# Patch arrays of 128 instead of 112 rows, and three weight evictions on ScalarE

**Trace summary.** One profiled execution on the slowest core, in us unless ns is written; L12 is line 12 of the kernel. 1 busy time (PEld: TensorE's weight loads), 2 busy tenths in 40 slices (PEclk: granted clock), 3 DMA queues, 4 the chain that ended last, 5 costly groups with the idle time before them and its releaser, 6 DMA issues.

```text
span 579.5 us, 12279 instructions
## 1 busy us (share of the span) xinstructions
PE 511.0 (88%) x4030; PEld 422.1 (73%) x4031; DVE 352.7 (61%) x1121; ACT 298.7 (52%) x734; POOL 153.9 (27%) x125
## 2 busy tenths in 40 slices
PE   2899979989888899999988989999999999999930
PEld 2899844545456677777655879999999999999930
DVE  1978955757466877777559845545682555544523
ACT  0045145566665555564430246776766676776610
POOL 0030211212010000000000026555555555556430
PEclk9999979999999999999999999999999999999985
DMA  8996000000000000000692012332223322223329
GB/s 236 280 270 200 1 1 0 1 1 2 0 1 3 2 21 23 23 23 21 252 429 90 1 36 42 44 52 42 41 44 42 48 45 43 41 41 43 41 23 300
DMA packets 30106, 41.23 MB, mean 71 GB/s; under 512 B 6038, under 2 KB 25788, under 8 KB 29612
## 3 DMA queue, kind: packets, MB, share of 16 engines
q1 hardware_dynamic: 17352, 26.83, 14.4%
q0 software_dynamic: 9216, 9.44, 11.3%
q10 hardware_dynamic: 3498, 4.46, 2.8%
HBM read 28.84 MB, written 11.87 MB: 70 GB/s over the span
## 4 chain that ended last, share of the span: by engine, by line
PE 59%; DVE 18%; DMA 11%; issue 5%; ACT 4%; SPq 1%; ACTq 0%; DVEq 0%; POOLq 0%
PE bank L1134 16%; DMA arena<-in_xwin_dram 7%; PE bank L1108 5%; PE scores_ps L1108 5%; PE bank L1112 3%; PE scores_ps L1112 3%; PE bank L844 3%; PE scores_ps L922 3%; DMA planes<-place_a,place_c 2%; DVE arena L1341 2%; PE bank L749 2%; PE bank L982 2%; DMA arena<-planes 1%; PE scores_ps L854 1%; PE bank L949 1%
## 5 line engine op out<-in xcount | busy, mean ns | idle before, releaser
L1134 PE MATMUL bank<-arena,vx 128*128 x576 | 106.2, 334 | 0.0
L433 POOL DMA_INDIRECT planes<-place_a,place_c x48 | 77.6, 1616 | 90.2 <-ACT place_a L728 59.8
L1134 PEld LDWEIGHTS bank<-arena,vx 128*128 128x128 f32 x576 | 92.3, 190 | 5.7
L698 ACT ACTIVATE arena<-arena 128x1158 f32 x48 | 56.0, 1169 | 62.2 <-ACT vx L710 35.8
L418 POOL DMA_INDIRECT rows<-x_rows,place_c x48 | 47.9, 998 | 94.7 <-DVE place_c L1567 80.4
L1745 DVE TENSOR_TENSOR place_a<-bank,place_a 128x192 f32<-128x192 f32 x48 | 17.2, 358 | 78.6 <-PE bank L1134 64.7
L710 ACT ACTIVATE vx<-scores_ps,arena 128x128 f32<-128x128 f32 x144 | 39.8, 375 | 17.3 <-PE scores_ps L1112 17.3
L710 ACT ACTIVATE vx<-bank,arena 128x128 f32<-128x128 f32 x144 | 39.8, 375 | 14.6 <-PE bank L1112 14.6
L1341 DVE TENSOR_TENSOR arena<-scores_ps,cst 128x876 f32<-128x876 f32 x32 | 34.1, 1067 | 6.7 <-PE scores_ps L925 6.3
L1108 PE MATMUL scores_ps<-vx,arena 128*128 128x128 f32 x288 | 36.1, 275 | 0.0
L1108 PE MATMUL bank<-vx,arena 128*128 128x128 f32 x288 | 36.1, 275 | 0.0
(11 more groups left out here) (301 smaller groups left out, 1072.1 us busy)
## 6 DMA issues: line engine op xcount, KB each, us to landing
arena<-in_w_dram SPq DMA_DIRECT2D x1, 4632.0 KB, 22.3
arena<-in_w_dram SPq DMA_DIRECT2D x1, 4608.0 KB, 14.9
arena<-in_xwin_dram SPq DMA_DIRECT2D x2, 2016.0 KB, 36.9
arena<-in_wpatch_dram SPq DMA_DIRECT2D x5, 756.0 KB, 16.1
planes<-zero SPq DMA_DIRECT2D x1, 2688.0 KB, 10.5
x_rows<-rows SPq DMA_DIRECT2D x8, 288.0 KB, 3.2
arena<-planes SPq DMA_DIRECT2D x4, 576.0 KB, 6.4
cst<-in_consts_dram ACTq DMA_DIRECT2D x1, 1050.0 KB, 12.8
```

Of the source, the lines that this page charges most:

```text
L433: pool.indirect_dma_start(out=planes, out_offset=bass.IndirectOffsetOnAxis(ap=to_row[:, t:t + 1].bitcast(U32), axis=0), in_=y2[:, t % 4, : ...
L698: A.activation(w1s[:, w, :], w1[:, ds(e * W1C, W1C)], ACT.Copy).then_inc(s["w1_copied"], 1)
L1134: last = nc.tensor.matmul(bank[5 + w][:, 0:D], hT[:, w, 128 * c:128 * (c + 1)], w2[:, c, ds(e0 * D, D)], start=c == 0, stop=c == FC - 1)
```

**Starting point.**

| | before |
|---|---|
| measured time, median of 3 | 583.52 us (583.46 to 583.53) |
| the profiled execution's own time | 581.54 us |
| its span in the trace | 579.5 us |
| TensorE, matmul, busy | 511.0 us (88%) |
| VectorE busy | 352.7 us (61%) |
| ScalarE busy | 298.7 us (52%) |
| chain that ended last: PE, DVE, DMA | 59%, 18%, 11% |
| in that chain, the DMA of the windows | 7% |

**Task.**

```python
xs = _shifted_concat(x)                      # x, right, left, down, up
tokens = _patchify(xs, PATCH)
normed = _layernorm(tokens, gamma, beta)
h = einsum('bnd,de->bne', normed, W) + b     # image rows
h = concatenate([h, text_rows(x_txt)], axis=1)
h = h + attn(_layernorm(h), Wqkv, bqkv, Wb1, Wb2, ..., Wproj, bproj, ln_w, ln_b, mn_w, mn_b)
h = h + ffn(_layernorm(h), ...)
```

**Modification.** The row count of the patch arrays (`KP`) goes from 112 to 128. The windows, the patch weights, their scales and sums, and the squares all take it from there, and the rows above 108 hold zeros. The three evictions that fill `wtok` and `wp` go from VectorE to ScalarE, behind its last square root and ahead of the dummy Tanh that loads the next activation table.

```diff
-KP = -(-KR // 16) * 16
+KP = 128
...
             nc.scalar.activation(ln[:, 3, :], ln[:, 2, :], ACT.Sqrt, bias=eps_t[:, :]).then_inc(s["sd_ready"], 1)
+            act.wait_ge(s["attn_bias_sums"], 1)
+            for f in range(2):
+                nc.scalar.activation(wtok[:, f, 0:D], bank[4][:, D * f:D * (f + 1)], ACT.Copy, scale=lnwb[:, f:f + 1])
+            nc.scalar.activation(wp[:, :, :].rearrange("p g n -> p (g n)"), bank[7][:, 0:GRP * D], ACT.Copy)
             nc.scalar.activation(vtok[:, 0:1], eps_t[:, :], ACT.Tanh)
...
             V.tensor_scalar(temp[:, 1:2], temp[:, 0:1], 0.1, 2.0, ALU.max, ALU.min)
-            for f in range(2):
-                V.tensor_scalar(wtok[:, f, 0:D], bank[4][:, D * f:D * (f + 1)], lnwb[:, f:f + 1], None, ALU.mult)
-            V.tensor_copy(wp[:, :, :].rearrange("p g n -> p (g n)"), bank[7][:, 0:GRP * D])
             V.tensor_tensor(attn_bias[:, :], bank[6][:, 0:D], bproj[:, :], ALU.add)
```

**Estimate beforehand.** It took DMA, through the window loads until 46.44 us, to bound the first 46 us. Statistics 5 to 6 us sooner and about 0.6 us from evictions, later stages shifting unchanged, made about 6 us less: 577.5 us, range 573.8 to 582.0.

**Effect.** Faster: a run takes 0.56% less time than it did.

| | before | after |
|---|---|---|
| measured time, median | 583.49 us (4 runs, 582.18 to 583.53) | 579.06 us (4 runs, 578.5 to 579.5) |
| ratio after to before | | 0.9944 (95% interval 0.9927 to 0.9962) |
| the profiled execution: time, span | 581.54 us, 579.5 us | 579.36 us, 577.3 us |
| in the chain that ended last: PE, DVE, DMA | 59%, 18%, 11% | 64%, 19%, 6% |

The change is faster, by about half a per cent and clear of the noise. The ratio makes it 3.3 us (2.2 to 4.3; 583.49 times 1 - 0.9944), the medians 4.4 us. In the comparisons further down the kernel before ran from 580.05 to 585.57 us around medians of 582.17 and 582.42 us, so the four runs of before in the table lie high, and the 3.3 us of the ratio are the better number. The two traces differ by 2.2 us in span.

The account below looks back on a forecast made before the run.

Parts of the forecast that it names:

- 112 rows spread badly and 128 evenly: Patch array loads: 112 rows spread badly over DMA engines and memory ports, 128 evenly; 350 to 417 GB/s instead of 248.
- 8 to 13: Window loads: us by which the windows land sooner, with 12.7 MB needing 31 to 36 us at 350 to 417 GB/s.
- Folded weight 2.5 to 4 us sooner: VectorE's folding of the patch weights: sooner only by what its second piece does, 2.5 to 4 us; TensorE's window matmuls follow.
- Statistics 5 to 6 us sooner: VectorE's adding of squares runs without the 1.5 us gap and an earlier similar one, so statistics start 5 to 6 us sooner.
- Evictions 0.6 us: Evictions of 0.73 and 0.54 us leave VectorE's path for ScalarE, idle until 76.69 us; about 0.6 us gained.
- The slower side, 1.1 MB more at the old rate: If packets or source set the slow rate, 4.6 us of zeros delay the windows' second half: near 587.5 us; chance slower 0.15.

**Why the prediction was right, and where its sum was off.**

The forecast was 577.5 us (573.8 to 582.0), faster by about 6 us; measured were 579.06 us, faster by 3.3 us by the ratio (2.2 to 4.3) and by 4.4 us by the medians. The direction and the reason, faster loads, were right. The size was not: the rows give 2.4 us up to the first norm where the sum had about 6, and the time lies in the range because that reached down to a gain of 1.5 us.

**Main cause.** The five pieces of patch weights load faster into 128 rows. The first 30 us moved 341 GB/s instead of 258 at the same busy share of the DMA engines, VectorE began folding the second piece at 13.38 us instead of 15.17, TensorE began the window matmuls at 35.59 instead of 37.43, and the norm statistics that follow came 1.9 us sooner. Of the 2.41 us by which the first norm came sooner, that is all but the evictions' 0.5. With only the weights loaded into 128 rows, everything computed on 112 and the evictions left in place, the kernel had 0.9955 of the time before (0.9936 to 0.9974); with only the windows loaded so, 0.9998 (0.9982 to 1.0014).

**That 112 rows spread badly and 128 evenly: right in effect.** The forecast read it from 248 GB/s for the patch arrays against 417 GB/s for the experts' weights at a similar busy share. With both arrays loaded into 128 rows and all computing left on 112 the kernel took 0.9968 of the time before (0.9949 to 0.9987), and TensorE began its window matmuls at 35.49 us, as in the changed kernel (35.59). In the changed kernel the windows landed at 38.2 us instead of 46.4, 8.2 us sooner, where the forecast had 8 to 13 (its 31 to 36 us for 12.7 MB fit that when counted from the first bytes, near 2.5 us). Why 112 rows are slow, engines and ports or something else, no run here shows; the size of the packets it is not, since that stayed the same. The Trainium skill (DMA: Bandwidth & Descriptors, The descriptor swizzle) has each DMA engine write one memory port in a 128-partition transfer. What becomes of 112 partitions it does not say there, and the traces show no ports.

**Folded weight 2.5 to 4 us sooner, by what its second piece does: the right path, somewhat too much.** The second piece came 1.79 us sooner, and TensorE's window matmuls 1.84.

**Statistics 5 to 6 us sooner, because the windows' landing at 46.44 us set the stage: the term that was off.** The chain of waits ran through that load, and the forecast took the load for the bound. Two other bounds lay close behind it. TensorE could not give the square sums before its window matmuls were done, and those follow the weights: VectorE was done adding 4.84 us sooner, but then waited 0.58 us for TensorE, and took the sums 4.18 us sooner. And GpSimd clears a buffer for 3.94 us right behind the square sums; VectorE's tensor_scalar on six values could not finish until that was over, and lasted 3.14 us where it had lasted 0.92. So 1.9 us were left for the statistics. With the windows alone loaded into 128 rows VectorE was done adding 2.24 us sooner, the instruction lasted 3.15 us and the kernel's time stayed. With the clearing moved ahead of the square sums the instruction took 0.17 us and the kernel 577.37 us, which shows the hold; 0.8 us of the 3.1 won there reached the first norm before TensorE's filler matmuls, and the product behind them that VectorE copies, became the bound. The Trainium skill (SBUF — State Buffer, Who interferes with whom) says that tensor_scalar can take a port pair that VectorE shares with GpSimd, and that the later of the two then blocks until the other's instruction ends. The traces agree: the tensor_scalar ends 0.03 us after the clearing, before and after.

**Evictions 0.6 us: right by the rows.** From the last reciprocal to the first norm it took 2.04 us instead of 2.54, and ScalarE, which the forecast called idle though it loads a table there, still stood idle for 1.08 us before its next work. Timed alone they gave 0.9967 (0.9946 to 0.9987), 0.8 to 3.1 us, which the rows explain only at its lower end; that is open.

**The slower side, 1.1 MB more at the old rate: it didn't come.** The bytes cost less than the better rate gave: the windows, last in that queue, landed 8.2 us sooner.

**What to carry to other kernels.**

A load that the chain of waits names is worth only what lies between it and the next bound; look for the engine that follows another load in the same stage, here TensorE behind the weights, before counting the whole wait. When a small instruction is far longer than its like elsewhere, compare its end with the ends of what other engines run, and check whether making it start sooner only makes it wait longer. An array of fewer than 128 rows, like the 112 here, can be cheaper to load with padding; the rate of 128-row loads in the same trace tells whether to try.

**What the runs showed of the hardware.**

In the first 30 us the loads into 112 rows, with others beside them, kept the DMA engines as busy as the same loads padded to 128 rows (a share of 0.95 and 0.96) and moved a quarter less (258 and 341 GB/s); so a high busy share alone did not mean that the rate was at its limit.

TensorE's granted clock falls to 0.50, the 1.2 of its two levels of 1.2 and 2.4 GHz, near the end of this stage, and not at the same place in each execution. In six of the eight traces it falls once, for some seven microseconds; with the changed kernel's clearing moved it falls once for half as long, and with the weights alone in 128 rows twice for half as long. The table by stretches (us; busy time and instructions of PE, PEld, DVE, ACT and POOL; granted clock; DMA share; GB/s), of before and then of the kernel with both loads in 128 rows:

```profile
72.00:75.00 3.00, 0.69 (x4) 0.52 (x4) 2.55 (x13) 1.80 (x3) 0.00 (x0) 1.00 0.00 0
75.00:78.00 3.00, 1.98 (x7) 1.39 (x8) 1.70 (x7) 0.85 (x3) 1.02 (x1) 0.52 0.01 3
78.00:81.00 3.00, 3.00 (x8) 1.19 (x7) 0.00 (x0) 0.54 (x3) 0.38 (x1) 0.50 0.01 3
```

```profile
60.00:63.00 3.00, 3.00 (x22) 2.90 (x20) 2.96 (x11) 0.89 (x2) 0.00 (x0) 1.00 0.00 0
63.00:66.00 3.00, 3.00 (x16) 2.95 (x17) 2.90 (x17) 0.00 (x0) 0.00 (x0) 0.59 0.02 5
```

Before it fell TensorE was mostly idle in the first (0.69 of 3 us) and busy throughout in the second. Where the low clock meets the ten filler matmuls they took 4.36 to 4.54 us instead of 3.39. With the evictions alone VectorE then waited 1.48 us for the product behind the fillers, more than the 0.5 us that the evictions are worth by the rows, so a single trace could not tell what they give.
